# Second attention: where the softmax denominators are inverted, and how the last ones reach their rows

### Which function is being tuned?

```python
def _L1_attn_ref(x, W_qkv, b_qkv, W_proj, b_proj):
    ...
    bias = slopes[:, None, None] * alibi
    scale = 1.0 / math.sqrt(D)
    scores = jnp.einsum('bhtd,bhsd->bhts', q, k) * scale + bias[None]
    w = jax.nn.softmax(scores, axis=-1)
    y = jnp.einsum('bhts,bhsd->bhtd', w, v)
    y = y.transpose(0, 2, 1, 3).reshape(B, T, C)
    return y @ W_proj + b_proj
...
x = x + _L1_attn_ref(_layernorm(x, axis=-1), ...)
x = x + 0.5 * _L1_ffn_ref(_layernorm(x, axis=-1), ...)
```

### What does the change do?

The denominators of a half step come back from DRAM as 128x16 (`DR`), VectorE inverts them there two units before the half step after it ends, they are written to a second DRAM tensor and read back repeated into `DEN`; `divide` only multiplies. For the last half step TensorE turns the four denominator rows into 128x16 (four matmuls with the accumulator copy as weights), VectorE inverts and repeats them along the free axis (`RE`), and TensorE turns them back with four matmuls against the identity; ScalarE copies the numerators to `XT`. The quarters' divisions, projections, additions and statistics are placed at other units, the third quarter's behind the loop.

```diff
-FIRST_OUT, SECOND_OUT = 117, 124
+FIRST_OUT, SECOND_OUT = 117, 122
...
-                    sp.dma_start(DEN[rows, columns], bcast(outs_dram[hs, :, DH1:DH1 + 1, :], [4, DH1, BANK])).then_inc(z.loads[k], 16)
+                    sp.dma_start(DR[:, hs % 2, :], outs_dram[hs, :, DH1:DH1 + 1, :].rearrange("h o (p k) -> h (o p) k", k=16)
+                                 ).then_inc(z.dens, 16)
+
+                def keep_inverse(hs):
+
+                    q, k = hs // 4, hs % 4
+                    sp.wait_ge(z.inverted, hs + 1)
+                    sp.dma_start(inverse_dram[hs].rearrange("h o (p k) -> h (o p) k", k=16), DR[:, hs % 2, :]).then_inc(z.rstored, 16)
+                    sp.wait_ge(z.rstored, 16 * (hs + 1))
+                    sp.dma_start(DEN[32 * q:32 * q + 32, k * BANK:(k + 1) * BANK], bcast(inverse_dram[hs], [4, DH1, BANK])
+                                 ).then_inc(z.loads[k], 16)
...
                     if s == STEPS1:
+                        keep_inverse(hs - 2)
                         continue
...
+                    if hs > 1:
+                        keep_inverse(hs - 2)
                 keep_out(HALVES - 2)
+                keep_inverse(HALVES - 2)
...
-                for k in range(3):
+                for k in range(2):
                     norm_root(act, g, last_norm, k)
                 take(HALVES - 1)
+                act.wait_ge(z.selected, 1)
+                act.activation(g.XT[P - 32:P, 3 * BANK:], num_bank[P - 32:P, :], ACT.Copy).then_inc(z.numerators, 1)
+                norm_root(act, g, last_norm, 2)
...
+                def invert(hs):
+
+                    dve.wait_ge(z.dens, 16 * (hs + 1))
+                    dve.reciprocal(DR[:, hs % 2, :], DR[:, hs % 2, :]).then_inc(z.inverted, 1)
+
                 def divide(k):
 
                     rows, columns = (P if k < 3 else P - 32), slice(k * BANK, (k + 1) * BANK)
                     dve.wait_ge(z.loads[k], 128 if k < 3 else 96)
-                    dve.reciprocal(DEN[0:rows, columns], DEN[0:rows, columns]).then_inc(z.inverted, 1)
-                    dve.wait_ge(z.inverted, DIVIDED.index(k) + 1)
                     dve.tensor_tensor(g.XT[0:rows, columns], g.XT[0:rows, columns], DEN[0:rows, columns], ALU.mult).then_inc(z.yt, 1)
 
+                def invert_last():
+
+                    last = HALVES - 1
+                    dve.wait_ge(z.turned, 1)
+                    dve.wait_ge(z.rstored, 16 * (last - 1))
+                    dve.reciprocal(DR[:, last % 2, :], den_bank[:, 0:16]).then_inc(z.inverted, 1)
+                    dve.wait_ge(z.inverted, HALVES)
+                    dve.tensor_copy(RE[:, :, :], bcast(DR[:, last % 2, :].unsqueeze(2), [P, 16, DH1])).then_inc(z.spread, 1)
+
                 def divide_last():
 
                     rows, columns = slice(P - 32, P), slice(3 * BANK, TOK)
-                    dve.wait_ge(z.selected, 1)
-                    dve.reciprocal(DEN[rows, columns], den_bank[rows, :]).then_inc(z.inverted, 1)
-                    dve.wait_ge(z.inverted, len(DIVIDED) + 1)
                     dve.wait_ge(z.selected, 2)
-                    dve.tensor_tensor(g.XT[rows, columns], num_bank[rows, :], DEN[rows, columns], ALU.mult).then_inc(z.yt_last, 1)
+                    dve.wait_ge(z.numerators, 1)
+                    dve.tensor_tensor(g.XT[rows, columns], g.XT[rows, columns], den_bank[rows, :], ALU.mult).then_inc(z.yt_last, 1)
...
+                    if gu % BT == 6 and gu > BT:
+                        invert(gu // BT - 1)
                     if gu == FIRST_OUT:
-                        for k in DIVIDED[:3]:
-                            divide(k)
-                    elif gu == FIRST_OUT + 2:
+                        divide(3)
+                        divide(0)
+                    elif gu == FIRST_OUT + 3:
                         add_out(0)
+                        last_stats(0)
+                    elif gu == SECOND_OUT:
+                        divide(1)
+                    elif gu == SECOND_OUT + 2:
                         add_out(1)
-                        last_stats(0)
                         last_stats(1)
-                    elif gu == SECOND_OUT:
-                        divide(2)
-                    elif gu == SECOND_OUT + 2:
-                        add_out(2)
-                        last_stats(2)
-                for k in range(3):
+                for k in range(2):
                     norm_inverse(dve, g, last_norm, k)
+                invert_last()
+                divide(2)
+                norm_apply_vector(dve, g, last_norm, 0, g.XNS)
                 divide_last()
-                for k in range(2):
-                    norm_apply_vector(dve, g, last_norm, k, g.XNS)
+                add_out(2)
+                last_stats(2)
+                norm_inverse(dve, g, last_norm, 2)
+                norm_apply_vector(dve, g, last_norm, 1, g.XNS)
                 add_out(3)
...
-                def select_last():
+                def turn_last():
...
-                    for k, into in ((1, den_bank), (0, num_bank)):
-                        pe.matmul(into[P - 32:P, :], SEL[:, k, :], OTS[:, (HALVES - 1) % 2, :], start=True, stop=True,
-                                  skip_group_check=True).then_inc(z.selected, 1)
+                    of = OTS[:, (HALVES - 1) % 2, :]
+                    for t in range(4):
+                        mm = pe.matmul(den_bank[:, 4 * t:4 * t + 4], of[:, t * P:(t + 1) * P], SEL[:, 32:36], start=True, stop=True)
+                    mm.then_inc(z.turned, 1)
+                    pe.matmul(num_bank[P - 32:P, :], SEL[:, 0:32], of, start=True, stop=True, skip_group_check=True
+                              ).then_inc(z.selected, 1)
+
+                def spread_last():
+
+                    pe.wait_ge(z.spread, 1)
+                    for t in range(4):
+                        mm = pe.matmul(den_bank[P - 32:P, t * P:(t + 1) * P], RE[:, 4 * t:4 * t + 4, :].rearrange("p h d -> p (h d)"),
+                                       g.ident[:, :], start=True, stop=True, skip_group_check=True)
+                    mm.then_inc(z.selected, 1)
...
                         project_out(0)
+                    elif gu == SECOND_OUT + 2:
                         project_out(1)
-                    elif gu == SECOND_OUT + 2:
-                        project_out(2)
                 multiply(last)
-                select_last()
+                turn_last()
+                spread_last()
+                project_out(2)
                 pe.wait_ge(z.exped, 2 * STEPS1 * UNITS)
                 norm_turn(pe, g, last_norm, 0, g.XNS, ps[0])
                 project_out(3)
```

More of the change, by code:

```diff
@@ L1598, in stage_alibi_attention @@
      z.mready, z.mturned, z.mhigh, z.mparted, z.msplit, z.mrows, z.scored, z.exped, z.multiplied, z.taken,
-     z.select, z.stored, z.selected, z.inverted, z.yt, z.yt_last, z.out, z.biased, z.added, z.logits, z.table) = (
+     z.select, z.stored, z.dens, z.inverted, z.rstored, z.yt, z.turned, z.spread, z.selected, z.numerators, z.yt_last, z.out, z.biased, z.added, z.logits, z.table) = (
         sem("at1_" + x) for x in (
         "factors vzero vready factored maxed reduced mready mturned mhigh mparted "
-        "msplit mrows scored exped multiplied taken select stored selected inverted yt yt_last out biased added "
+        "msplit mrows scored exped multiplied taken select stored dens inverted rstored yt turned spread selected numerators yt_last out biased added "
         "logits table").split())
@@ L1608, in stage_alibi_attention @@
     outs_dram = nc.dram_tensor("at1_outs_dram", [HALVES - 1, 4, 32, BANK], F32).ap()
+    inverse_dram = nc.dram_tensor("at1_inverse_dram", [HALVES - 1, 4, 1, BANK], F32).ap()
     with ExitStack() as tmp:
@@ L1617, in stage_alibi_attention @@
         DEN = sb("DEN", [P, TOK])
-        SEL = sb("SEL", [P, 2, 32])
+        SEL = sb("SEL", [P, 36])
+        DR, RE = sb("DR", [P, 2, 16]), sb("RE", [P, 16, DH1])
         KU, QU = sb("KU", [P, UPPERS, 2, SEQ], BF16), sb("QU", [P, UPPERS, 2, SEQ], BF16)
@@ L1768, in _ @@
                 sp.dma_start(FAC[:, :, :], g.i["c_factor"]).then_inc(z.factors, 16)
-                sp.dma_start(SEL[:, :, :], g.i["c_select"]).then_inc(z.select, 16)
+                sp.dma_start(SEL[:, :], g.i["c_select"]).then_inc(z.select, 16)
                 for hs in range(HALVES):
@@ L2385, in arrays @@
     apart = np.abs(r[:, None] - r[None, :])[:, None, :]
-    select = np.zeros([P, 2, 32], np.float32)
+    select = np.zeros([P, 36], np.float32)
     for h in range(4):
+        select[32 * h + DH1, 32 + h] = 1
         for d in range(DH1):
-            select[32 * h + d, 0, DH1 * h + d] = 1
-            select[32 * h + DH1, 1, DH1 * h + d] = 1
+            select[32 * h + d, DH1 * h + d] = 1
     a["c_select"] = select
```

### What does the profiler show before the change?

One profiled execution on the slowest core, in us unless ns is written; L12 is line 12 of the kernel. 1 busy time (PEld: TensorE's weight loads), 2 busy tenths in 40 slices (PEclk: granted clock), 3 DMA queues, 4 the chain that ended last, 5 costly groups with the idle time before them and its releaser, 6 DMA issues. The chain is left out here.

```text
span 1234.5 us, 21616 instructions
## 1 busy us (share of the span) xinstructions
PE 1149.7 (93%) x7431; PEld 576.2 (47%) x7431; DVE 850.4 (69%) x1779; ACT 718.9 (58%) x944; POOL 531.2 (43%) x577
## 2 busy tenths in 40 slices
PE   4899999999999998879997999999999998787998
PEld 1444444444444485368984222222222222546896
DVE  6366667666666555864426899999999996585442
ACT  3687787787787615612215177777777776451221
POOL 0056656656756700338853014322422331035884
PEclk9899999999999998979999999999999998697999
DMA  4001001001011100427752212211121110223765
GB/s 127 1 7 25 19 24 41 18 24 38 21 24 35 30 25 6 170 65 194 178 116 63 71 42 61 65 53 54 56 60 58 55 38 14 92 84 99 194 171 122
DMA packets 56194, 81.41 MB, mean 66 GB/s; under 512 B 19348, under 2 KB 37144, under 8 KB 55472
## 3 DMA queue, kind: packets, MB, share of 16 engines
q1 hardware_dynamic: 44040, 70.30, 18.6%
q0 software_dynamic: 10880, 8.86, 4.9%
q10 hardware_dynamic: 1192, 1.19, 0.3%
HBM read 55.02 MB, written 15.60 MB: 57 GB/s over the span
## 5 line engine op out<-in xcount | busy, mean ns | idle before, releaser
L1911 ACT ACTIVATE at_PR<-psum 128x1024 f32<-128x1024 f32 x256 | 248.1, 1021 | 110.8 <-PE psum L2140 108.8
L1977 DVE TENSOR_REDUCE at_MX<-psum 128x1 f32<-128x512 f32 x468 | 298.7, 685 | 11.3 <-PE psum L2112 8.1
L486 ACT ACTIVATE PR<-psum 128x1024 f32<-128x1024 f32 x144 | 141.0, 1027 | 73.5 <-PE psum L774 60.2
L774 PE MATMUL psum<-Q,K 64*128 64x512 f32 (+3 forms) x768 | 143.5, 502 | 1.2 <-ACT PR L486 1.2
L491 ACT ACTIVATE PR<-PR 128x1024 f32<-128x1024 f32 x144 | 144.6, 1062 | 0.0
L786 PE MATMUL psum<-PR,V 128*64 128x512 f32 (+3 forms) x768 | 137.4, 489 | 0.1
L2157 PE MATMUL psum<-at_PR,at_VG 128*32 128x512 f32 x1024 | 136.8, 607 | 0.0
L1848 POOL TENSOR_TENSOR at_PR<-at_PR,at_FAC 128x512 f32<-128x512 f32 x64 | 81.2, 1268 | 107.1 <-ACT at_PR L1911 107.1
L463 POOL TENSOR_SCALAR_AFFINE_SELECT PR<-PR 128x256 f32<-128x256 f32 (+1 forms) x112 | 59.1, 542 | 158.0 <-ACT PR L491 157.5
L1456 PE MATMUL psum<-moe_XGT,moe_WE 128*128 128x256 f32 x512 | 124.5, 388 | 1.2 <-ACT moe_XGT L1144 1.2
L1141 ACT ACTIVATE moe_GL<-psum 128x512 f32<-128x512 f32 x64 | 38.2, 597 | 132.4 <-PE psum L1456 111.2
(11 more groups left out here) (256 smaller groups left out, 1798.5 us busy)
## 6 DMA issues: line engine op xcount, KB each, us to landing
moe_WE<-in_c_We SPq DMA_DIRECT2D x32, 768.0 KB
XB<-at_r_dram SPq DMA_DIRECT2D x32, 256.0 KB, 3.9
at_outs_dram<-at_OTS SPq DMA_DIRECT2D x15, 256.0 KB, 2.2
moe_rows_dram<-XNS SPq DMA_DIRECT2D x2, 1152.0 KB, 10.4
moe_spare_dram<-moe_zeros SPq DMA_DIRECT2D x2, 1024.0 KB, 13.1
moe_sum_dram<-XB SPq DMA_DIRECT2D x2, 1024.0 KB, 3.9
moe_SG<-moe_spare_dram SPq DMA_DIRECT2D x8, 256.0 KB, 4.9
at_KU<-in_c_max_krows SPq DMA_DIRECT2D x16, 128.0 KB
```

What stands on the lines that cost most here:

```text
L486: act.activation(PR[u][:, :, :], S[(b + u) % 2][:, :, :], ACT.Tanh, scale=SCALE0 / CLAMP).then_inc(z.clamped, 1)
L774: mm = pe.matmul(S[(b + u) % 2][:, h, at:at + w], K[row[h], b, j * P:(j + 1) * P], Q[row[h], b, q:q + w], start=True, stop=True)
L1911: act.activation(PR[:, gu % PRS, 2 * r:2 * r + 2, :].rearrange("p h n -> p (h n)"), g.psum[:, 2 * r * BANK:(2 * r + 2) * BANK], ACT.Exp).t ...
L1977: dve.tensor_reduce(MX[:, c // 32 % 2, 8 * (c % 2) + 4 * pair + I % 4, khalf:khalf + 1], bank(("max", c))[:, :], AX, ALU.max).then_inc(z.r ...
```

### How long did it take before?

| what | us |
|---|---|
| median of three runs | 1230.98 |
| the profiled execution, its own time | 1236.2 |
| its span | 1234.5 |
| three reciprocals of 96 or 128x512 at L1994, from | 1018.82, 1022.79, 1026.78 |
| one output projection (4 tiles) at 1027.01 | 1.13 |
| last maxima transposed for the rows, row copy on VectorE | 1018.61 |
| last accumulator copied by ScalarE (L1902) | 1052.22, for 0.58 |
| division of the last half step done (L2005) | 1058.04 |
| last logits done | 1069.88 |
| next stage's first matmul | 1071.07 |

### What did the forecast say?

The prediction took VectorE to bound the sixteen half steps, then TensorE and ScalarE until the stage's end. Its terms, -5.7 + 2.5 - 2 = -5.2 us, gave 1225.8 us, range 1219.5 to 1231.

### Faster or slower?

Run time stayed within half a per cent, down by 0.48%.

The changed kernel takes 1227.47 us (median of 20 runs, 1222.48 to 1232.12) against 1231.8 us of the kernel before on the same chips (20 runs, 1228.2 to 1236.75). The ratio is 0.9952, interval 0.9939 to 0.9965: 0.5% faster, 4.3 to 7.5 us.

The account below looks back on a forecast made before the run.

Parts of the forecast that it names:

- end of the loop: After the maxima: projections and ScalarE no longer wait on VectorE's long reciprocals; about 5.7 us come off.
- maxima loop: Stretch that VectorE bounds: thirteen small 128x16 reciprocals added at 0.2 us each, about 2.5 us back.
- tail: After the last accumulator copy: long reciprocal goes, third projection, addition and statistics move in; 2 us gained.
- The rival in the forecast: Inverses stall VectorE's loop waiting for loads, 0.5 us a half step; with low clock on VectorE's chain about 1234 us.
- the branch with the clock up: In the tail: VectorE's chain sets the end, about 3 us sooner after the last accumulator copy; slightly favoured.
- the branch with the clock down: In the tail: the clock falls all the same and the tail is about 1.5 us longer.

### Why was the prediction right in its sum and wrong in two of its terms?

The forecast was 1225.8 us from -5.7 (end of the loop), +2.5 (maxima loop) and -2 (tail). Measured were 1227.47 us, a gain of 5.9 us by the ratio; the traces put it at -6.6, 0.0 and -0.2. The sum came out by luck: the cost of the small reciprocals was put 2.5 us too high, the gain of the tail 1.8 us too high, and these two misses nearly cancel.

**The end of the loop, -5.7 us: right in its mechanism, 0.9 us too small, and the cause of the outcome.** The forecast said that TensorE, whose queue is in order, stands at the two output projections while VectorE takes three 3.3 us reciprocals, and that ScalarE, and with it the whole loop, idles for it (7.72 us in one piece). In the changed kernel no projection waits, ScalarE idles 1.12 and 1.35 us in front of the exponentials behind a projection, and the stretch from the last maxima to the last accumulator copy went from 34.19 to 27.59 us. This 6.6 us is the whole of what was measured. Up to the last exponentials it is 6.16 us (30.62 to 24.46); the other 0.45 us is a term the forecast didn't have: before the change ScalarE waited 0.99 us for the third quarter's statistics ahead of the last accumulator copy, and the change moved them behind it. The forecast named only half of why the stall goes, though: it gave the credit to the short inverses. The stall needed two things, three long reciprocals in a row on VectorE and both projections at one place of TensorE's queue. With the long reciprocals back and only the new placement kept, the stretch took 28.92 us (one wait of 1.29 us is left); with the short inverses kept and both projections put at one place again it took 27.64 us. Either alone keeps 5.3 or 6.55 of the 6.6 us (the third quarter's 0.45 us in both), so the two gains must not be added. The price of the reciprocal is in the rows: 3.34 us for 128x512, where the product of the same shape takes 0.69. The Trainium skill, page "VectorE: DVE Perf Modes", section "Walkthrough: the 8-slice pipeline in each mode", says that the reciprocal runs as a hardware iterative divide with a repeat count of 8; the trace agrees in that the reciprocal is the longer one, 4.8 times the product; the count of 8 isn't shown by it.

**Thirteen small reciprocals at 0.2 us, +2.5 us: this step failed.** The forecast charged each small reciprocal of VectorE among the maxima 0.2 us, since it read the profile page's 143.3 us of waits of TensorE's weight loads for VectorE's maxima as "VectorE sets the pace". What was measured is zero: the thirteen half steps took 277.58 us before, 277.56 with the small reciprocals, 277.61 with them taken out again. One reciprocal takes 0.16 us from its start to the next reduction's, and VectorE had that much room. But the room is small, about 0.2 us a half step: four more reciprocals there (0.45 us) made each half step that holds them 0.43 us longer, the stretch 5.2 us longer and the kernel 5.4 us slower than with one. So VectorE does set the pace as soon as it gets some 0.2 us more to do in a half step, and the term was zero for its size, not because VectorE is free. Which engine paces the loop below that isn't shown; no run gave TensorE or ScalarE more work there. The rival in the forecast, that VectorE would wait for the loads of the denominators, didn't come: none of the fifteen small reciprocals waited. Neither wait in the profile gives this room: the weight loads waited 143.3 us for VectorE, which looks like a loop with none, and the matmuls of the same line 1.8 us in all, which looks like a loop with plenty.

**The tail, -2 us: this step failed too; it was -0.2.** The forecast leant on the clock staying up (3 us gained) against its falling (1.5 us lost), and counted 2 gained. The clock fell to 0.50, later than before (10.0 us after the last accumulator copy against 7.1), and the last logits took 3.43 us in both. So the branch with the clock up didn't come, and the branch with the clock down had put the tail 1.5 us longer where it was 0.2 us shorter. Each figure is from one trace, and tails of this kind differ by some 2 us from one execution to the next; but the total bears them out, since with 6.6 us gained in the loop its interval (4.3 to 7.5 us) leaves the rest at most 0.9 us of gain, not 2. The pieces were priced well: from the first turning matmul to the end of the last spreading one it took 2.9 us, forecast 3.2, where selecting and the long reciprocal took 4.4 before. With VectorE's 32x512 reciprocal put back alone, the last quarter's product came 3.0 us later and the tail took 20.46 instead of 16.89 us. By the timeline, the change spends this on the third quarter's projection, addition and statistics, which now stand in the tail (an addition of 0.69, statistics of 1.15 us and the root behind them in VectorE's queue). What it gets for the move is the 0.45 us at the end of the loop named above. No run moved the third quarter back alone.

**The clock.** The forecast set TensorE's idle time before (3.80 us behind the selecting matmuls) beside the low clock that followed, and hoped for a higher one without it. In the changed kernel idle places of 1.70 and 0.95 us are left, and they don't explain the fall: with matmuls whose results nobody uses put into them (0.41 and 0.30 us of idle time left), the clock fell at the same work (mean 0.82 against 0.80, then 0.50) and the tail was 16.72 us. What would keep it up stays open; no run here shows it.

### What carries over to other kernels?

An instruction put into an in-order queue next to a slow producer stops everything behind it: ask of each such place when the engine arrives and when the data are ready, and count a repair by whichever of "make it sooner" and "ask for it later" is done first, since the second adds little (1.3 or 0.05 us of 6.6 here). A waiting weight load isn't a waiting matmul, and neither says how much room an engine has in a loop: try added instructions of known length, of more than one size, since here 0.16 us was free and 0.45 us more was paid nearly in full. And a repeated (broadcast) operand is cheaper to invert before it is repeated: 128x16 took 0.24 us where each of the long ones took 3.3. Here that was worth 1.3 us of the loop once the placement was mended.

### What did the runs show of the hardware?

The clock's fall doesn't follow the tail's instruction stream alone. The kernel with four more small reciprocals a half step has the changed kernel's tail, instruction for instruction, and the same 27.6 us in front of it, but its clock fell 0.6 us after the last accumulator copy, came back 7.4 us after it and fell again:

```profile
1052.00:1056.00 4.00, 3.28 (x18) 1.70 (x11) 1.56 (x8) 0.71 (x2) 0.00 (x0) 0.75 0.02 4
1056.00:1060.00 4.00, 4.00 (x16) 2.84 (x15) 1.79 (x6) 0.59 (x1) 0.00 (x0) 0.50 0.00 0
1060.00:1064.00 4.00, 2.54 (x17) 2.13 (x15) 2.98 (x15) 1.06 (x3) 0.00 (x0) 0.90 0.00 0
```

There one projection took 2.08 us and the next 1.06, and the tail 18.73 us. The other kernel with four more reciprocals, which differs only in their operand and in its first maxima coming some 8 us later, kept the full clock until 10.4 us after the copy, and its tail took 16.45 us. So a tail of this kind varies by some 2 us from one execution to the next, and differences of that size between two single traces aren't read as the edit's. The Trainium skill, page "TensorE: Matmul & The Clock Gate", section "Part 1: The HAM clock gate", says that the default state is throttled and activity releases the throttle. The kernel before agrees: behind its 2.77 us wait at the projections the projection took 2.08 us instead of 1.13, and the clock was 0.70 as the mean of 1026 to 1034 us, 0.88 in 1034 to 1042 and 1.00 in 1042 to 1050, under the loop's dense work. What holds the clock in the tail isn't shown by these runs.
